# Attention's second run: q and k turned by VectorE's block transpose, and the one-pass spread

## The diff under test

q and k are turned by VectorE's block transpose (32x32 blocks) into one PSUM bank, q first and then k; the loads place the blocks so that the block transposes make whole ones. VectorE turns the next pair first in each pair's time, ahead of `keep_raw`. DRAM holds q, k and v apart. The spread becomes one pass of a rounded and a remaining part of the reciprocal that lie in two rows (`rec_both`), and the first spread after each sum stands in the second half of the next pair. `px` has two banks. The diff, cut to its core:

```diff
-                            sp.dma_start(qkv_dram[bass.ds(n, 1), :, t * P:(t + 1) * P, a, :].rearrange("n q p d -> p (n q) d"),
+                            sp.dma_start(qkv_dram[bass.ds(n, 1), :, a, t * P:(t + 1) * P, :].rearrange("n q p d -> p (n q) d"),
...
-        qkv = s.sb("qkv", [P, 4, GT, 3, P])
+        qk = s.sb("qk", [P, 4, 2, SEQ])
+        vs = s.sb("vs", [P, 4, GT, P])
...
+        rec_both = s.sb("rec_both", [P, SEQ], F32R)
         column = s.sb("column", [P, 2, 32])
-        spread = s.sb("spread", [P, 4, 2, DH])
-        turned = s.ps("turned", [P, 2, SEQ])
+        second = s.sb("second", [P, 1])
+        spread = s.sb("spread", [P, 4, 2, DH], F32R)
         pS = s.ps("pS", [P, 2, 2, SEQ])
+        flat = s.ps("flat", [P, SEQ])
         pO = s.ps("pO", [P, SEQ])
-        px = s.ps("px", [P, SEQ])
+        px = s.ps("px", [P, 2, SEQ])
...
-        later = [((0, 0), "spread", 2), ((0, 1), "spread", 3), ((1, 1), "sums", 1),
-                 ((2, 0), "spread", 4), ((2, 1), "spread", 5), ((3, 0), "spread", 6), ((3, 1), "spread", 7),
-                 ((4, 0), "out", 0), ((4, 1), "out", 1), ((5, 0), "out", 2), ((5, 1), "out", 3)]
-        own = [((6, 1), "sums", 0), ((7, 0), "spread", 0), ((7, 1), "spread", 1)]
+        later = [((0, 0), "spread", 1), ((0, 1), "spread", 2), ((1, 0), "spread", 3), ((1, 1), "sums", 1),
+                 ((2, 1), "spread", 4), ((3, 0), "spread", 5), ((3, 1), "spread", 6), ((4, 0), "spread", 7),
+                 ((4, 1), "out", 0), ((5, 0), "out", 1), ((5, 1), "out", 2), ((6, 0), "out", 3)]
+        own = [((6, 1), "sums", 0), ((7, 1), "spread", 0)]
...
-                def load(n, p):
-                    sp.dma_start(qkv[:, p % 4].rearrange("p t a d -> p t (a d)"),
-                                 qkv_dram[bass.ds(n, 1), p].rearrange("n (t p) a d -> p (n t) (a d)", p=P)
-                                 ).then_inc(qkv_landed[p % 4], 16)
+                def load_qk(n, p):
+                    for c in range(4):
+                        rows = slice(32 * c, 32 * c + 32)
+                        sp.dma_start(qk[rows, p % 4].rearrange("i a (b j) -> i (a b) j", j=32),
+                                     qkv_dram[bass.ds(n, 1), p, 0:2, :, rows].rearrange("n a (b i) j -> i (n a b) j", i=32)
+                                     ).then_inc(qk_landed[p % 4], 16)
+
+                def load_v(n, p):
+                    sp.dma_start(vs[:, p % 4], qkv_dram[bass.ds(n, 1), p, 2].rearrange("n (t p) d -> p (n t) d", p=P)
+                                 ).then_inc(v_landed[p % 4], 16)
...
+                            coming = (n, p + 4) if p < 4 else (n + 1, p - 4)
+                            wait_at(sp, k_turned, m + 1, ready)
+                            load_qk(*coming)
                             wait_at(sp, pv_ready, m + 3, ready)
-                            load(*((n, p + 4) if p < 4 else (n + 1, p - 4)))
-                        if p == 5 and not (isinstance(n, int) and n == 0):
-                            wait_at(sp, px_free, USES * n + 1, ready)
+                            load_v(*coming)
...
+                load_qk(0, 0)
                 sp.dma_start(gamma[:], gamma_dram).then_inc(landed, 16)
-                sp.dma_start(wo[:], wo_dram).then_inc(landed, 16)
+                load_v(0, 0)
+                for p in range(1, 4):
+                    load_qk(0, p)
+                    load_v(0, p)
+                sp.dma_start(wo[:], wo_dram).then_inc(wo_landed, 16)
...
+                    wait_at(dve, qk_landed[p % 4], 128 * n + (64 * (p // 4) + 64), ready)
+                    if not (isinstance(n, int) and m == 0):
+                        wait_at(dve, k_free, m, ready)
+                    if not (isinstance(n, int) and m < 2):
+
+                        wait_at(dve, score_ready, GT * m - GT, ready)
+                    dve.transpose(flat[:], qk[:, p % 4, 0, :]).then_inc(q_turned, 1)
                     wait_at(dve, q_turned, m + 1, ready)
-                    dve.tensor_scalar(qT[:, v, :], turned[:, 0, :], scale[:, p:p + 1], None, ALU.mult).then_inc(hi_ready, 1)
-                    wait_at(dve, k_turned, m + 1, ready)
-                    dve.tensor_copy(kT[:, v, :], turned[:, 1, :]).then_inc(hi_ready, 1)
+                    dve.tensor_scalar(qT[:, v, :], flat[:], scale[:, p:p + 1], None, ALU.mult).then_inc(hi_ready, 1)
                     wait_at(dve, hi_ready, 2 * m + 1, ready)
-                    dve.scalar_tensor_tensor(out=qT_lo[:, v, :], in0=turned[:, 0, :], scalar=scale[:, p:p + 1],
+                    dve.scalar_tensor_tensor(out=qT_lo[:, v, :], in0=flat[:], scalar=scale[:, p:p + 1],
                                              in1=qT[:, v, :].bitcast(F32), op0=ALU.mult, op1=ALU.subtract
                                              ).then_inc(q_free, 1)
+                    wait_at(dve, q_free, m + 1, ready)
+                    dve.transpose(flat[:], qk[:, p % 4, 1, :]).then_inc(k_turned, 1)
+                    wait_at(dve, k_turned, m + 1, ready)
+                    dve.tensor_copy(kT[:, v, :], flat[:]).then_inc(hi_ready, 1)
                     wait_at(dve, hi_ready, 2 * m + 2, ready)
-                    dve.tensor_tensor(kT_lo[:, v, :], turned[:, 1, :], kT[:, v, :].bitcast(F32), ALU.subtract
+                    dve.tensor_tensor(kT_lo[:, v, :], flat[:], kT[:, v, :].bitcast(F32), ALU.subtract
                                       ).then_inc(k_free, 1)
...
                 def keep_raw(n, p):
                     m = PAIRS * n + p
                     wait_at(dve, pv_ready, m + 3, ready)
-                    if p % 4 == 0 and not (isinstance(n, int) and n == 0):
-
-                        wait_at(dve, px_free, USES * n - 8 if p < 4 else USES * n - 3, ready)
+                    if not (isinstance(n, int) and n == 0):
+
+                        wait_at(dve, divided, m + (1 - PAIRS), ready)
                     dve.tensor_copy(raw[:, p, :], pO[:]).then_inc(raw_kept, 1)
 
-                def use(what, n, which, number):
+                def use(what, n, which, number, bank):
                     wait_at(dve, px_psum, number + 1, ready)
                     if what == "sums":
-                        dve.reciprocal(rec[:], px[:]).then_inc(rec_ready, 1)
-                        wait_at(dve, rec_ready, 2 * n + which + 1, ready)
+                        dve.reciprocal(rec[:], px[:, bank, :]).then_inc(rec_made, 1)
+                        wait_at(dve, rec_made, 2 * n + which + 1, ready)
                         dve.sem_inc(px_free, 1)
+                        dve.tensor_copy(rec_both[:], rec[:]).then_inc(rec_rounded, 1)
+                        wait_at(dve, rec_rounded, 2 * n + which + 1, ready)
+                        dve.scalar_tensor_tensor(out=rec_both[:], in0=rec_both[:].bitcast(F32), scalar=second[:, 0:1], in1=rec[:],
+                                                 op0=ALU.mult, op1=ALU.add).then_inc(rec_ready, 1)
                     elif what == "spread":
                         wait_at(dve, raw_kept, PAIRS * n + which + 1, ready)
-                        dve.tensor_tensor(o[:, which, :], raw[:, which, :], px[:], ALU.mult).then_inc(px_free, 1)
+                        dve.tensor_tensor(o[:, which, :], raw[:, which, :], px[:, bank, :], ALU.mult).then_inc(divided, 1)
+                        wait_at(dve, divided, PAIRS * n + which + 1, ready)
+                        dve.sem_inc(px_free, 1)
...
+                        if not last_pair(n, p):
+                            turn_pair(*((n, p + 1) if p + 1 < PAIRS else (n + 1, 0)))
                         if not (isinstance(n, int) and n == 0 and p == 0):
                             keep_raw(*((n, p - 1) if p else (n - 1, PAIRS - 1)))
-                        here = use_at(n, p, 0)
-                        if here:
-                            use(*here)
-                        if not last_pair(n, p):
-                            turn_pair(*((n, p + 1) if p + 1 < PAIRS else (n + 1, 0)))
-                        here = use_at(n, p, 1)
-                        if here:
-                            use(*here)
+                        for half in range(2):
+                            here = use_at(n, p, half)
+                            if here:
+                                use(*here)
 
                 dve.sem_inc(pv_ready, 2)
...
-                def turn_pair(n, p):
-                    m = PAIRS * n + p
...
...
                         wait_at(pe, rec_ready, 2 * n + (which // 4 + 1), ready)
-                        last = pe.matmul(px[:], spread[:, which % 4].rearrange("p v d -> p (v d)"), rec[:], start=True, stop=True)
+                        last = pe.matmul(px[:, bank, :], spread[:, which % 4].rearrange("p v d -> p (v d)"), rec_both[:], start=True, stop=True)
                     else:
+                        wait_at(pe, divided, PAIRS * n + PAIRS, ready)
...
-                turn_pair(0, 0)
-                pe.wait_ge(landed, 32)
+                pe.wait_ge(wo_landed, 16)
...
```

(77 more changed lines are left out.)

## The program it belongs to

```python
q, k, v = (split(q), split(k), split(v))
q = _head_rmsnorm(q, q_gamma)
k = _head_rmsnorm(k, k_gamma)
sim = jnp.einsum('bhid,bhjd->bhij', q, k)
sim = jnp.tanh(sim / SOFTCLAMP) * SOFTCLAMP
sim = sim * DIM_HEAD ** (-0.5)
attn = jax.nn.softmax(sim, axis=-1)
out = jnp.einsum('bhij,bhjd->bhid', attn, v)
out = out.transpose(0, 2, 1, 3).reshape(b, n, HEADS * DIM_HEAD)
return out @ Wo
```

## The kernel as it stood

| | |
|---|---|
| median of 3 runs | 2726.24 us (2724.82 to 2732.91) |
| the profiled execution: its time, its span | 2724.11 us, 2722.4 us |
| busy, share of the span: PE, DVE, ACT, POOL | 82%, 54%, 44%, 42% |
| TensorE's granted clock from 1000 to 1020 us | 1.00 of full speed |
| DMA engines busy from 1000 to 1020 us | 0.34 |
| DMA packets in all | 246786, of them under 512 B 12577 |

### Its profile

One profiled execution on the slowest core, in us unless ns is written; L12 is line 12 of the kernel. 1 busy time (PEld: TensorE's weight loads), 2 busy tenths in 40 slices (PEclk: granted clock), 3 DMA queues, 4 the chain that ended last, 5 costly groups with the idle time before them and its releaser, 6 DMA issues. The chain is left out here.

```text
span 2722.4 us, 50377 instructions
## 1 busy us (share of the span) xinstructions
PE 2221.4 (82%) x15500; PEld 1545.4 (57%) x15500; DVE 1470.1 (54%) x2269; ACT 1192.6 (44%) x1396; POOL 1148.1 (42%) x712
## 2 busy tenths in 40 slices
PE   4079994999879999999998508999587953999978
PEld 1079993777634555455544307998364531666646
DVE  4933334776634444443453593333584568666667
ACT  2022223666567666766673102222123433666622
POOL 2034443777757656765663103444001112444400
PEclk9589996999989999999998858999798975999989
DMA  4859944666632222222220456994301100000001
GB/s 154 328 165 300 300 110 129 200 201 188 190 124 82 71 77 69 89 67 76 69 89 8 150 217 192 303 299 85 106 31 56 58 31 23 24 31 31 24 28 46
DMA packets 246786, 328.35 MB, mean 121 GB/s; under 512 B 12577, under 2 KB 213665, under 8 KB 234017
## 3 DMA queue, kind: packets, MB, share of 16 engines
q1 hardware_dynamic: 228256, 301.93, 33.8%
q0 software_dynamic: 18432, 25.18, 4.9%
HBM read 230.60 MB, written 100.66 MB: 122 GB/s over the span
## 5 line engine op out<-in xcount | busy, mean ns | idle before, releaser
L1129 POOL TENSOR_TENSOR attn_total<-attn_total,attn_pr 128x1024 f32<-128x1024 f32 x128 | 303.9, 2374 | 206.1 <-ACT attn_pr L1151 198.0
L1146 ACT ACTIVATE attn_pr<-attn_pS 128x1024 f32<-128x1024 f32 x256 | 248.1, 1021 | 224.9 <-PE attn_pS L1184 224.9
L1151 ACT ACTIVATE attn_pr<-attn_pr 128x2048 f32<-128x2048 f32 x128 | 244.8, 1912 | 9.8
L1196 PE MATMUL attn_pO<-attn_pr,attn_qkv 128*64 128x512 f32 x1024 | 248.0, 605 | 1.3 <-ACT attn_pr L1151 1.3
L869 POOL TENSOR_TENSOR heads_rn<-heads_ss,const_minus_half 128x16 f32<-128x16 f32 x64 | 207.0, 3248 | 78.0 <-DVE heads_ss L825 77.3
L631 PE MATMUL moe_b_pH<-moe_b_xgT,moe_b_w 128*128 128x128 f32 x1536 | 185.7, 280 | 0.0
L631 PE MATMUL moe_a_pH<-moe_a_xgT,moe_a_w 128*128 128x128 f32 x1536 | 185.1, 280 | 0.0
L631 PEld LDWEIGHTS moe_b_pH<-moe_b_xgT,moe_b_w 128*128 128x128 f32 x1536 | 176.9, 194 | 7.9 <-issue 7.9
L631 PEld LDWEIGHTS moe_a_pH<-moe_a_xgT,moe_a_w 128*128 128x128 f32 x1536 | 176.3, 193 | 7.9 <-issue 7.9
L1125 POOL TENSOR_TENSOR attn_total<-attn_pr 128x1024 f32<-128x1024 f32 x64 | 152.3, 2380 | 60.9 <-ACT attn_pr L1151 56.4
L938 PE MATMUL heads_pc<-heads_w,heads_xT 128*128 128x512 f32 x384 | 153.3, 399 | 8.7 <-DVE heads_xT_lo L818 8.7
(11 more groups left out here) (411 smaller groups left out, 4823.0 us busy)
## 6 DMA issues: line engine op xcount, KB each, us to landing
moe_a_w<-in_w SPq DMA_DIRECT2D x48, 1024.0 KB, 6.1
qkv<-heads_qkv SPq DMA_DIRECT2D x96, 512.0 KB, 3.3
attn_qkv<-qkv SPq DMA_DIRECT2D x64, 768.0 KB, 4.4
moe_b_w<-in_w SPq DMA_DIRECT2D x48, 1024.0 KB, 6.1
moe_a_w<-in_w SPq DMA_DIRECT2D x48, 256.0 KB, 8.8
moe_b_w<-in_w SPq DMA_DIRECT2D x48, 256.0 KB, 8.8
all_x<-x SPq DMA_DIRECT2D x16, 512.0 KB, 5.9
gz<-mamba_proj_gz SPq DMA_DIRECT2D x32, 256.0 KB, 2.0
```

Source lines behind the costliest of these rows:

```text
L1129: pool.tensor_tensor(total[:, p], total[:, p], pr[:, b, :, j, :], ALU.add).then_inc(added, 1)
L1146: act.activation(pr[:, p % 2, :, j, :], pS[:, j % 2], ACT.Tanh).then_inc(tanh_ready, 1)
L1151: act.activation(keys, keys, ACT.Exp, scale=CLAMP * DH ** -0.5).then_inc(exp_ready, 1)
L1196: last = pe.matmul(pO[rows, :], qkv[:, p % 4, j, 2, rows], pr[:, p % 2, v, j, :], start=(j == 0), stop=(j == GT - 1))
```

## Measured

The kernel now needs 2.9% more time.

| | time, us | against before |
|---|---|---|
| before | 2725.53 (2722.71 to 2732.91, 4 runs) | |
| after | 2806.26 (2802.20 to 2812.96, 4 runs) | 1.0294 (1.0265 to 1.0323) |

The change makes the kernel slower by 81 us. The parts of the page of the kernel after that differ: each engine's busy time, share of the span and instructions, then the packets.

What follows compares the result with a forecast made beforehand. TensorE was taken to bound the kernel; its 14.7 us saving per 87 us batch would be eaten by VectorE's loop (88 to 90 us), adding 8 to 24 us over eight batches and some 5 at the start: 2743 us, range 2695 to 2795.

Steps and rivals of the forecast that it cites:

- serial loop: Around VectorE in each pair: last use 0.69 us, turn 4.35, keeping raw values 0.69, values 1.87, waits 0.55, next use.
- a spread in the second half: A pair whose next use in the loop is a spread of the reciprocal: 8.4 us.
- the second sum in the second half: One of a batch's eight pairs, given no time of its own in the 88 to 90 us sum.
- the three with out projections: Pairs whose next use is an out projection of 3.56 us: 11.7, 14 and 12.3 us.
- behind the second sum, behind the first sum: Pair with the 3.36 us reciprocal and two new roundings on VectorE: about 12.4 us instead of 10.
- the batch: Eight pairs of the attention stage together: 88 to 90 us against 87 before.
- Two roundings of 1.1 to 1.5 us together: New VectorE operations behind each sum's reciprocal, 1.1 to 1.5 us for both.
- The turn, 4.35 us: VectorE's chain of six per pair: 2.84 us of the known four, 1.3 of transposes, 0.2 of gaps.
- The base of 87 us a batch: Time of a batch before the change, from 464 transposes, that is 58 pairs, in 630 us.
- TensorE's saving: Transposes 1.03 us a pair, a spread 1.05 cut to 0.24: 1.84 us a pair, 14.7 a batch.
- The start: Start waits for loads cut into 128-byte pieces: some 5 us more.

## Looking back

### Why the prediction was wrong

**The direction and the mechanism were right.** The forecast said that VectorE's copy out of `pO`, the single PSUM bank of the values, put behind the turn of q and k, would close a serial loop of last use, turn, copy, values and next use, and eat what TensorE saves. The measured outcome, 81 us slower, has this as its main cause: TensorE, which had no such wait before, waited 127.5 us for that copy in 650 us of the stage. With this one copy moved between the turns of q and k the kernel took 2741 us instead of 2806; with the reciprocal's roundings out in both kernels the same move took it from 2793 to 2703 us.

**The range was wrong.** It predicted 2743 us, 2695 to 2795; the time was 2806. The steps that failed are terms of the loop: the roundings behind the first sum and the turn were priced too low, and the fallen clock and the gap ahead of the turn not at all.

| from a pair's first scores to the next pair's, us | predicted | measured |
|---|---|---|
| a spread in the second half | 8.4 | 10.15 and 9.79 |
| the second sum in the second half | 8.4 to 10.4, what its 88 to 90 leave | 11.07 |
| the three with out projections | 11.7, 14, 12.3 | 12.87, 14.21, 12.41 |
| behind the second sum | 12.4 | 14.85 |
| behind the first sum | 12.4 | 18.06 |
| the batch | 88 to 90 | 103.4 |

By these rows, of the 13 to 15 us by which a batch was missed, the roundings make about 3, the clock about 4 (the values' 1.74 us more and the spread's 0.3, in two pairs), the turn and the gap ahead of it most of the others.

- *Two roundings of 1.1 to 1.5 us together.* At one place this is the largest miss. Behind the second sum they took 0.43 and 0.75 us, within the estimate; behind the first, with GpSimd adding at the same time, 1.54 and 2.85, about 3 us more. The prediction priced them as if VectorE were alone. With both taken out and the spread in two passes again the kernel took 2793 us.
- *The clock.* No term stood for it. During the idle 8.60 us behind the first sum the granted clock fell to half, and the next values took 3.68 us instead of 1.94; behind the second sum, 5.39 us idle, they took 3.68 to 3.69 as well. After waits of 1.8 and 2.3 us in the same batch they took 1.94. The mean granted clock was 0.93 from 900 to 1400 us, 1.00 before; with the copy between the turns and no roundings it was 0.98.
- *The turn, 4.35 us.* It took 4.86: 0.73 us a transpose instead of 0.65, and 0.1 us at each of five joints where VectorE waits for its own last operation. Ahead of it stood 0.65 to 1.24 us behind each division, where the prediction had nothing. These two make most of what the plain pairs cost more.
- *The base of 87 us a batch* was an average with the light first batch in it; a steady batch before took 90.4. By this term alone the forecast was 3 us a batch too high.

TensorE's saving was close: 1.03 us a pair for the transposes, but 0.62 a spread (0.43 us left, not 0.24). That makes 13.2 us a batch instead of 14.7.

The start came out near its number, some 5 us for which the prediction had no row: it was 6 us later than before, when the 2 us by which the earlier stages ended later are taken off. With q and k loaded in pieces of 512 bytes the first scores came 5.2 us earlier, and the steady batches stayed as they were. The wait was for something else than the forecast named, though. The first pair's q and k were ready at 764.0 us; TensorE waited on for `wo`, whose load the change issues behind the loads of four pairs, at 770.0 us instead of 755.2:

```profile
776.87 0.80 PE L1211 MATMUL attn_pS<-attn_qT,attn_kT 64*128 64x512 f32 x2 [34.37 <-DMA attn_wo<-in_wo]
```

The end of the stage had no term. In the kernels with two `px` banks the time from the last copy out of `pO` to the last addition was 29 to 31 us, in those with one 38 to 40.

**The one-pass spread by itself brings nothing.** With TensorE turning q and k again, and the one-pass spread kept in its new places, the kernel took 2731 us, 1.0016 of before. The roundings take 4.4 us behind both sums of a steady batch there, hold up the copy and through it TensorE, which waited 34.1 us for it in 650 us of the stage; that this is as much as the passes save is the likely reading, but the new places were not timed apart. With the copy between the turns, taking the roundings out and putting the second pass back brought the kernel from 2741 to 2703 us; what of these 38 us is the roundings themselves and what the clock was not told apart.

### What to carry to other kernels

Before work moves to an engine with idle time, follow what that engine must release: here VectorE was busy for 58% of the span and still stopped TensorE, since one copy of 0.68 us that frees a single PSUM bank stood behind 4.9 us of work that was not urgent. Try such a copy in the middle of the long chain: of three places for it the two ends cost 2806 and 2776 us and the middle 2741. Price a chain from dependent operations and under the load of the other engines: here two roundings cost 4.4 us in company and 1.2 alone, and TensorE came back from waits of 5 us and more at half the clock. Look also at what the change does to the order of the loads at the start and to the end of the stage, which an average over the middle hides.

### What the hardware showed that was not expected

**VectorE behind GpSimd.** The same rounding took 0.43 us and the same multiply-add 0.75 us when GpSimd stood still, 1.54 and 2.85 when it added up exponentials. The operations end close behind GpSimd's, as when one waits for the other: GpSimd's addition ended at 1043.88 and the cast at 1044.17; the next addition ran from 1044.23 to 1046.58, and the multiply-add, put down from 1044.28, ended at 1047.13, 0.55 us after it. The Trainium skill states this rule in "SBUF — State Buffer", section "Who interferes with whom": "A DVE instruction with two SBUF inputs contends with a GpSimd instruction that reads SBUF", and copies and casts can contend as well; whoever issues later waits. The trace agrees, 2.85 against 0.75 us. It shows the order too: once, behind the last batch's first sum, VectorE's multiply-add came first. It took its 0.75 us, and GpSimd's addition 2.73 instead of 2.35:

```profile
1554.55 0.75 DVE L1110 SCALAR_TENSOR_TENSOR attn_rec_both<-attn_rec_both,attn_second,attn_rec 128x512 fp32r<-128x512 f32 x1
...
1554.79 2.73 POOL L1163 TENSOR_TENSOR attn_total<-attn_pr 128x1024 f32<-128x1024 f32 x1 [0.55 <-ACT attn_pr L1189]
```

The operations of the turn, none of which reads more than one tensor from SBUF, do not show it: they took 0.69 to 0.75 us with GpSimd at work and without.

**Waiting for oneself.** In the chain, an operation followed the one before by 0.79 to 0.86 us; in the kernel before, the same four, which took nothing from the operation just ahead of them, by 0.60 to 0.66. A wait on VectorE's own last result costs some 0.2 us, with the overlap that is lost.

**The block transpose** of 128x512 float32 from SBUF into PSUM took 0.73 us, close to a copy of that size (0.68). TensorE had needed 1.03 us for q and k together.
